# A language model block on one core: the first steps of every engine written out in an order of their own

**Profiler page.** One profiled execution on the slowest core, in us unless ns is written; L12 is line 12 of the kernel. 1 busy time (PEld: TensorE's weight loads), 2 busy tenths in 40 slices (PEclk: granted clock), 3 DMA queues, 4 the chain that ended last, 5 costly groups with the idle time before them and its releaser, 6 DMA issues. The chain is left out here.

```text
span 1038.5 us, 26004 instructions
## 1 busy us (share of the span) xinstructions
PE 986.2 (95%) x8192; PEld 823.5 (79%) x8192; DVE 758.0 (73%) x1932; ACT 709.9 (68%) x1609; POOL 764.8 (74%) x1102
## 2 busy tenths in 40 slices
PE   0579999999999999999999999999999999999998
PEld 0347888888888888888888888888888888888887
DVE  4677778778777777877877777787787677777553
ACT  2567777776767677677676767767767677777654
POOL 4656777777777777777777777777777687776655
PEclk9989999999999999999999999999999999999999
DMA  5233344444344344334443434433443343443322
GB/s 179 58 72 71 74 97 86 79 92 88 82 87 102 73 91 95 87 79 91 91 80 86 102 75 90 94 87 81 89 93 78 86 95 75 91 100 67 78 62 62
DMA packets 229031, 89.46 MB, mean 86 GB/s; under 512 B 206112, under 2 KB 224032, under 8 KB 228896
## 3 DMA queue, kind: packets, MB, share of 16 engines
q1 hardware_dynamic: 222752, 71.01, 33.5%
q0 software_dynamic: 6144, 16.79, 5.3%
HBM read 20.65 MB, written 16.78 MB: 36 GB/s over the span
## 5 line engine op out<-in xcount | busy, mean ns | idle before, releaser
L447 POOL TENSOR_TENSOR hid_l<-hid,hid_h 128x512 f16<-128x512 f32 x192 | 222.5, 1160 | 14.5 <-ACT hid_h L616 12.4
L890 DVE SCALAR_TENSOR_TENSOR hid<-ps_u,sg 128x512 f32<-128x512 f32 x192 | 131.1, 683 | 114.2 <-POOL hid_l L447 94.6
L1068 PE MATMUL ps_g<-y_t,gate_w 128*128 128x256 f16 x1536 | 199.4, 273 | 0.3 <-ACT sg L610 0.3
L1068 PE MATMUL ps_u<-y_t,up_w 128*128 128x256 f16 x1536 | 199.1, 273 | 0.0
L1099 PE MATMUL ps_d<-down_w,hid_h 128*128 128x256 f16 x768 | 178.0, 273 | 1.5 <-POOL hid_l L447 1.5
L1099 PE MATMUL ps_d<-down_w,hid_l 128*128 128x256 f16 x768 | 178.0, 273 | 0.0
L1068 PEld LDWEIGHTS ps_g<-y_t,gate_w 128*128 128x128 f16 x1536 | 150.4, 98 | 30.3 <-issue 0.5
L1068 PEld LDWEIGHTS ps_u<-y_t,up_w 128*128 128x128 f16 x1536 | 150.3, 98 | 17.1
L366 POOL DMA_INDIRECT raw<-table,idx_all x128 | 135.4, 1058 | 27.5 <-issue 15.3
L555 ACT ACTIVATE sq_junk<-ps_k 128x256 f32<-128x256 f32 x128 | 48.7, 381 | 125.0 <-PE ps_k L995 125.0
L992 PE MATMUL ps_k<-wqkv_h,x_t 128*128 128x512 f16 x256 | 98.5, 385 | 34.7 <-DMA x_t<-x_hl 34.4
(11 more groups left out here) (95 smaller groups left out, 2271.2 us busy)
## 6 DMA issues: line engine op xcount, KB each, us to landing
out<-result SPq DMA_DIRECT2D x64, 256.0 KB
raw<-table,idx_all POOLq DMA_INDIRECT x128, 3.2
x_t<-x_hl SPq DMA_TRANSPOSE x64
o_t<-o_hl SPq DMA_TRANSPOSE x64, 3.9
y_t<-y_hl SPq DMA_TRANSPOSE x64, 3.1
wqkv_f<-w_qkv SPq DMA_DIRECT2D x1, 768.0 KB, 4.3
gate_i<-w_gate SPq DMA_DIRECT2D x1, 768.0 KB, 7.5
up_i<-w_up SPq DMA_DIRECT2D x1, 768.0 KB, 9.0
```

The costliest lines, as they stand in the source:

```text
L447: pool.tensor_tensor(hid_l[:, 2 * p:2 * p + 2, :], hid[:, p, :, :], hid_h[:, 2 * p:2 * p + 2, :], ALU.subtract).then_inc(hl_done, 1)
L890: dve.scalar_tensor_tensor(hid[:, p, :, :], ps_u[:, :, :], 0.5 / INT8, sg[:, n % 2, :, :], ALU.mult, ALU.mult).then_inc(hid_done, 1)
L1068: last = pe.matmul(dst[:, j, :], w[:, c, cols], y[:, half, c, :, :].rearrange("p t d -> p (t d)"), start=(half == 0 and j == 0 and c == 0) ...
```

**Old kernel.**

- median of 3 runs: 1039.67 us (1038.92 to 1041.72)
- profiled execution, its own time: 1040.81 us
- its span in the trace: 1038.5 us
- PE busy: 986.2 us, 95%
- PEld busy: 823.5 us, 79%
- DVE busy: 758.0 us, 73%
- ACT busy: 709.9 us, 68%
- POOL busy: 764.8 us, 74%

**Computes.**

```python
# x: (128, 128) token ids; weight: (32000, 256)
# fake_quantize_tcfp8, blocks of 32 features
amax = jnp.max(jnp.abs(wb), axis=-1, keepdims=True)
scale = jnp.where(amax > 0, amax / MAX_VAL, 1.0)
q = _quant_e4m3(wb / scale) * scale          # e = clip(floor(log2|x|), -6, 8); round to 2**(e - 3)
h = jnp.take(w_q, indices, axis=0)

# attention on layernorm(h), with 16 heads of 16 features
q, k, v = jnp.split(x @ W_qkv, 3, axis=-1)
q = rmsnorm(q, qn_w)
k = rmsnorm(k, kn_w)
q = jax.nn.relu(q)                            # after split_heads
k = jax.nn.relu(k)
kv = jnp.einsum('bhnd,bhne->bhde', k, v)
out = jnp.einsum('bhnd,bhde->bhne', q, kv)
normalizer = jnp.einsum('bhnd,bhd->bhn', q, k.sum(axis=2)) + EPS_DEN
out = (out / normalizer[..., None]) @ W_out + b_out
h = h + out

# feed-forward on layernorm(h), weights are int32 times 1/127
gate = jnp.einsum('bsd,hd->bsh', x, wg)
up = jnp.einsum('bsd,hd->bsh', x, wu)
h = h + jnp.einsum('bsh,dh->bsd', jax.nn.silu(gate) * up, wd)
```

**Modification.** In each of the five engine programs a new function `opening()` lists, one by one, the functions of the first steps: steps 0 to 10 on the DMA queue of SyncE, 0 to 14 on GpSimd, 0 to 12 on ScalarE, 0 to 13 on VectorE and 0 to 11 on TensorE. The loop over steps begins behind it. Each engine does the same functions for the same groups as before over these steps, and the waits inside the functions are the same; only their order within the engine differs. The conversions of the weights, which stood at steps of the loops, are now places in these lists: on ScalarE `high_weights` comes behind `x_high(0)`, on VectorE `low_weights` behind `scale_rows(2)` and `masks` behind `stats_1(2)`, on GpSimd `sign_weights` behind `gather(2, 1)`. The lags of ScalarE and VectorE are renumbered (26 and 17 less), which leaves their repeated order as it was.

```diff
--- before.py
+++ after.py
...
+            def opening():
+                turn_x(0)
+                turn_x(1)
+                turn_o(0)
+                turn_x(2)
+                turn_x(3)
+                turn_o(1)
+                turn_y(0)
+                turn_o(2)
+                turn_x(4)
+                turn_y(1)
+                turn_x(5)
+                turn_o(3)
+                turn_y(2)
+                turn_o(4)
+                turn_x(6)
+                turn_y(3)
+                store(0)
...
+                store(2)
+                turn_y(6)
+                turn_y(7)
+
             def step(s):
                 g = s
                 if live(g):
@@ -331,7 +364,8 @@
                 if live(g):
                     turn_y(g)
 
-            for s in range(NG + 8):
+            opening()
+            for s in range(11, NG + 8):
                 step(s)
             for s in range(2):
                 sp.wait_ge(stored[s], 16 * (NG // 2))
@@ -447,6 +481,187 @@
                 pool.tensor_tensor(hid_l[:, 2 * p:2 * p + 2, :], hid[:, p, :, :], hid_h[:, 2 * p:2 * p + 2, :],
                                    ALU.subtract).then_inc(hl_done, 1)
...
+            def opening():
+                gather(0, 1)
+                gather(0, 0)
+                gather(1, 0)
+                gather(1, 1)
+                block_scale(0)
+                gather(2, 0)
+                gather(2, 1)
+                sign_weights()
+                block_scale(1)
+                variance_1(0)
+                rstd_1(0)
+                offset_1(0)
+                gather(3, 0)
+                block_scale(2)
+                x_low(0)
+                variance_1(1)
+                rstd_1(1)
+                gather(3, 1)
+                offset_1(1)
+                gather(4, 1)
+                gather(4, 0)
+                variance_1(2)
+                key_variance(0)
+                key_rstd(0)
+                block_scale(3)
+                query_eps(0)
+                x_low(1)
+                rstd_1(2)
+                gather(5, 1)
+                offset_1(2)
+                gather(5, 0)
+                block_scale(4)
+                variance_1(3)
+                x_low(2)
+                key_variance(1)
...
+            def opening():
+                magic_number(0)
+                magic_number(1)
+                norm_1(0)
+                x_high(0)
+                bias_to_psum()
+                high_weights()
+                up_weights()
+                magic_number(2)
+                key_relu(0, 0)
+                key_square(0, 0)
+                query_relu(0)
+                query_square(0)
+                key_square(0, 1)
+                key_relu(0, 1)
+                norm_1(1)
+                value(0, 0)
+                value(0, 1)
+                x_high(1)
+                magic_number(3)
+                high_out_weights()
+                o_high(0)
+                norm_1(2)
+                x_high(2)
+                key_relu(1, 0)
+                key_square(1, 0)
+                query_relu(1)
+                query_square(1)
+                key_square(1, 1)
+                key_relu(1, 1)
+                value(1, 0)
+                value(1, 1)
+                magic_number(4)
+                norm_1(3)
+                x_high(3)
+                down_weights()
+                o_high(1)
+                key_square(2, 0)
+                key_relu(2, 0)
+                key_square(2, 1)
+                key_relu(2, 1)
+                query_relu(2)
+                value(2, 0)
+                value(2, 1)
+                query_square(2)
+                norm_2(0)
+                y_high(0)
...
+                key_relu(10, 1)
+                value(10, 0)
+                o_high(9)
+
             def step(s):
-                g = s - 29
+                g = s - 3
                 if live(g):
                     value(g, 1)
-                if s == 2:
-                    high_out_weights()
-                g = s - 33
+                g = s - 7
                 if live(g):
                     gate_silu(g, 2)
-                g = s - 29
+                g = s - 3
                 if live(g):
                     query_relu(g)
                     query_square(g)
-                g = s - 33
+                g = s - 7
                 if live(g):
                     hidden_high(g, 0)
-                g = s - 31
+                g = s - 5
                 if live(g):
                     norm_2(g)
                     y_high(g)
-                g = s - 32
+                g = s - 6
                 if live(g):
                     gate_silu(g, 0)
-                g = s - 33
+                g = s - 7
                 if live(g):
                     hidden_high(g, 1)
-                if s == 27:
-                    bias_to_psum()
-                if s == 30:
-                    up_weights()
-                g = s - 26
+                g = s
                 if live(g):
                     magic_number(g)
-                if s == 31:
-                    down_weights()
...
+            def opening():
+                block_max(0)
+                block_inverse(0)
+                scale_rows(0)
+                shift_rows(0)
+                grid_rows(0)
+                row_values(0)
+                stats_1(0)
+                block_max(1)
+                moments_1(0)
+                block_inverse(1)
+                minus_mean_1(0)
+                scale_rows(1)
+                block_max(2)
+                shift_rows(1)
+                grid_rows(1)
+                row_values(1)
+                stats_1(1)
+                block_inverse(2)
+                scale_rows(2)
+                low_weights()
+                shift_rows(2)
+                moments_1(1)
+                grid_rows(2)
+                row_values(2)
+                minus_mean_1(1)
+                stats_1(2)
+                masks()
+                add_bias(0)
+                moments_1(2)
+                query_sum(0)
+                block_max(3)
+                query_var(0)
+                minus_mean_1(2)
+                block_inverse(3)
+                scale_rows(3)
+                kv_out(0)
+                shift_rows(3)
+                grid_rows(3)
+                denominator(0)
+                inverse_den(0)
+                normalise(0)
+                row_values(3)
+                o_low(0)
+                stats_1(3)
+                block_max(4)
+                low_out_weights()
+                moments_1(3)
+                query_sum(1)
+                block_inverse(4)
+                residual_1(0)
+                minus_mean_1(3)
+                query_var(1)
+                add_bias(1)
+                scale_rows(4)
+                kv_out(1)
+                stats_2(0)
+                shift_rows(4)
+                denominator(1)
+                grid_rows(4)
...
+            def opening():
+                project_kv(0, 0)
+                project_q(0)
+                project_kv(0, 1)
+                query_sums(0)
+                kv_product(0, 0)
+                kv_product(0, 1)
+                attend(0, 0)
+                attend(0, 1)
+                project_kv(1, 0)
+                project_q(1)
+                project_kv(1, 1)
+                project_out(0)
+                query_sums(1)
+                kv_product(1, 0)
+                kv_product(1, 1)
+                attend(1, 0)
+                attend(1, 1)
+                project_kv(2, 0)
+                project_kv(2, 1)
+                project_q(2)
+                kv_product(2, 0)
+                kv_product(2, 1)
+                query_sums(2)
+                project_out(1)
+                project_kv(3, 0)
+                project_kv(3, 1)
+                attend(2, 0)
+                attend(2, 1)
+                project_q(3)
+                kv_product(3, 0)
+                gate(0, 0)
+                up(0, 0)
+                kv_product(3, 1)
+                query_sums(3)
+                gate(0, 1)
+                up(0, 1)
+                gate(0, 2)
+                project_out(2)
+                project_kv(4, 0)
+                project_kv(4, 1)
+                attend(3, 0)
+                attend(3, 1)
+                project_q(4)
+                up(0, 2)
+                down(0, 0)
...
-            for s in range(NG + 6):
+            opening()
+            for s in range(12, NG + 6):
                 step(s)
```

More of the change, by code:

```diff
@@ L448, in hidden_low @@
                                    ALU.subtract).then_inc(hl_done, 1)
+            def opening():
[34 more added lines that the diff above has]
+                key_variance(1)
+                key_rstd(1)
+                rstd_1(3)
+                offset_1(3)
+                gather(6, 0)
+                query_eps(1)
+                x_low(3)
+                variance_2(0)
+                key_variance(2)
+                key_rstd(2)
```

(347 more changed lines are left out.)

331 lines of the change are left out of this document (293 added, 38 removed).

**After the run.** The edit saved 1.3% of the run time.

The changed kernel takes 1025.78 us (median of 4 runs, 1025.45 to 1026.67) against 1039.34 us of the kernel before on the same chip (median of 4 runs, 1038.92 to 1041.72). The ratio is 0.9866, with a 95% interval of 0.9849 to 0.9883: 1.3% faster. The profiled execution took 1025.45 us, with a span of 1023.7 us, 14.8 us less than the span before.

What follows compares the result with a forecast made beforehand. The prediction took TensorE to bound the kernel from 104 us on, so only what lies ahead could change. Start 10, ramp 5 and clock 1 sum to 16 us gained, giving 1023.5 us, range 1015 to 1031.

Steps and rivals of the forecast that it cites:

- The start: Ahead of TensorE's first matmul: block_max(0) can begin at about 7.7 us, first matmul at about 24 instead of 34.4; 10 us gained.
- The 1 us charged for `sign_weights`: GpSimd: weights land at 11.6 us, sign_weights holds it 2.9 us between block_scale(0) and variance_1(0), costing about 1 us.
- waits of 3.8 and 2.2 us: VectorE before the change: waits while doing masks and low weights first, so its first block maximum begins at 16.9 us.
- The ramp: TensorE's 12.6 us of gaps between first matmul and 104 us: new order closes a third to a half, 5 us.
- the three waits that it named: TensorE, groups 1 to 3: waiting for q_sum, turned o and the issue ahead of project_q fills the rest of every 13 us.
- the loop over the PSUM tile of the queries: In the ramp, a loop through ps_q (quantise, project, square, sum) adds up to some 9 us.
- The clock: TensorE's clock ahead of 104 us, averaging 0.87 and 0.93 in two stretches, was to give back 1 us.
- The other side: Gathers queue behind weight loads, engines wait across, unsettled pipeline reaches repeated steps; early start lost, 1046 us; slower 0.03.

**Why the prediction was nearly right, and what it got wrong.**

**Main cause.** Of the 13.6 us gained (1039.34 to 1025.78 us), about two thirds are the start. With nothing but the conversions of the weights moved behind the quantisation of the first group, the kernel took 1030.85 us against 1039.67, 8.8 us less, and its first matmul began at 24.95 us instead of 34.41. The rest is the order of the ramp: with the conversions back at their old places and all else in the new order it took 1033.47 us, 6.2 us less, 2.0 of which were again an earlier first matmul (32.4 us) and do not add to the 8.8. From about 104 us on TensorE hardly waits (26.00 of 26 us busy from 104 to 130 us and 400.00 of 400 us from 400 to 800, in both kernels), so every microsecond by which it starts earlier or waits less ahead of that reaches the end.

**The start (forecast 10 us).** In the traces of the two kernels the first matmul begins at 34.41 and 25.24 us, 9.2 us apart. The forecast of about 24 us was 1.2 us too early: it put the issue of the first transpose at about 20 us, and it was at 21.4. Two terms were too small. The 1 us charged for `sign_weights` (GpSimd's conversion of the attention weights) was 1.6: it waited for the weights until 12.8 us where the forecast had them at 11.6, and `variance_1(0)`, whose input was ready at 14.1 us, stood behind it and `block_scale(1)` and began at 15.7. The second term was put at nothing. VectorE waited 2.4 us for the rows of group 2, so `block_max(2)` began at 19.04 us; on GpSimd `block_scale(2)` waited for it, and `x_low(0)` stood behind that and began at 20.2 us, though its input from ScalarE was ready at 19.35. The low weights, behind the same wait of VectorE, were the last thing that the first matmul needed, at 25.2 us.

**Its reading of what held the start was incomplete.** It named VectorE's masks and low weights with their waits of 3.8 and 2.2 us, and took the new place of `sign_weights` on GpSimd only as a cost. With the conversions moved on VectorE and ScalarE and `sign_weights` left at its old place, the first block maximum began at 7.7 us, and the kernel still took 1039.59 us against 1039.67. GpSimd stood waiting for the weights until 11.7 us and worked on them until 14.2, did two gathers, and gave the scale at 16.6 us; VectorE waited 8.5 us for it. Two engines held the same chain in parallel, and freeing VectorE alone gave nothing. The Trainium skill, "Perfetto Trace Analysis", section "Tensor Engine Instruction (MATMUL, LD_WEIGHTS)", says that ScalarE, VectorE and GpSimd are strictly first in, first out. By that rule, the trace agrees: no later function of GpSimd passed `sign_weights` in its wait of 6.2 us.

**The ramp (forecast 5 us).** TensorE's gaps behind its first matmul went from 12.6 to 8.0 us, 4.6 us less: the size was right. It is a balance, though, which the forecast did not draw: the three waits that it named (for the sums of the squared queries, for the transposed attention output, and for the issue ahead of `project_q`) fell from 10.7 to 1.2 us, and others, which it did not name, rose from 1.9 to 6.8 us. The largest are now one for the issue ahead of `kv_product` (2.8 us, 0.9 before) and one of `attend` for VectorE's `kv_out` (1.8 us, none before). That the gain came about through the loop over the PSUM tile of the queries was only argued, and no run shows it. In the new order `project_q` of group 3 follows that of group 2 by 9.8 us instead of 12.9 and group 2 follows group 1 by 11.6 instead of 13.3, but group 1 follows group 0 by 13.5 instead of 11.1. Putting VectorE's two quantising functions `shift_rows` and `grid_rows` ahead of `residual_1` in four steps, on top of the moved conversions, gained nothing (ratio to before 0.9921 against 0.9920). Cutting the written-out lists off at 49 us and at 70 us gave 0.9897 and 0.9881, against 0.9866 for the whole, with gaps of 11.6, 9.4 and 8.0 us, and 13.3 us with the conversions alone. These are ratios to the time before, and the gain grows with the length of the lists. Neighbours in this series have overlapping intervals; its two ends do not. Whether all engines' orders are needed, and which matters most, stays open: no run took the new order on one engine alone, apart from that one position on VectorE.

**The clock (forecast 1 us): not shown.** In the two traces TensorE's total busy time fell from 986.2 to 985.0 us, 1.2 us, for the same 8192 matmuls, and the granted clock stood at 0.87 and 0.93 in two stretches of 26 us before and at 0.87 in only one after. But the clock differs as much between executions of one kernel. Of 31 executions of the kernel before that were timed beside the experiments, 12 had a mean granted clock of 0.995 and took 1040.16 to 1041.84 us, and 19 had 0.997 or 0.998 and took 1038.11 to 1040.25 us. The traced one had 0.995. The four executions of the changed kernel had 0.995 or 0.996, no more than before, so no gain from the clock is seen over the executions. The medians, 13.6 us apart, fit the start and the gaps alone (9.2 + 4.6 = 13.8 us). The two traces, whose spans are 14.8 us apart, fit the sum with the busy time (15.0 us); the profiled execution of before took 1040.81 us, 1.5 us more than the median of 1039.34. So of the 16 us forecast the start gave 9.2 of its 10 and the ramp 4.6 of its 5, and the clock's 1 us is not seen.

**The other side did not come.** It was that gathers queue behind the weight loads and that an unsettled pipeline is handed to the repeated steps. The first half exists and is small: the first seven gathers land 4.8 us after their issue (median, 8.2 at most), where the first seven of before took 2.9 (6.0 at most), and the attention weights land 5.4 us after theirs instead of 4.3. The second is not seen: TensorE is busy for 25.99 of 26 us from 78 to 104 us.

**What to carry to other kernels.**

When engines run fixed lists, write down, for the first output, everything that stands ahead of its chain on every engine, and move all of it at once; in this kernel moving it on VectorE and ScalarE gained nothing, and moving it on GpSimd as well 8.8 us. Here the weight conversions, which wait for a load, did best behind the first work that can run without the weights. Where the middle of a kernel keeps its bounding engine busy throughout, the gain ends at the start and the ramp: here it was 13.6 us, where TensorE had been idle for 47 us ahead of 104 us.

**What the runs showed of the hardware.**

Gathers and weight loads issued together took longer, both of them. In the start of the changed kernel `gather(2)` is issued at 10.0 and 11.3 us, amid the weight loads, and its block maximum can begin only at 19.04 us. The view of the gathers in the first 20 us ends with:

```profile
DMA to landing us min/median/max: 2.7/4.8/8.2
```

The loads show it too. With the conversions moved on VectorE and ScalarE alone, GpSimd stands at `sign_weights` from 5.5 to 14.2 us and issues no gather. With `sign_weights` moved as well it issues four there, at 5.8, 7.0, 10.0 and 11.3 us. The load of the gate weights, issued at 8.7 us, took from issue to landing, in this order:

```profile
gate_i<-w_gate SPq DMA_DIRECT2D x1, 768.0 KB, 7.5
```

```profile
gate_i<-w_gate SPq DMA_DIRECT2D x1, 768.0 KB, 9.0
```

TensorE's granted clock fell more than once in a ramp with gaps. Granted clock and busy time of chosen stretches, of the changed kernel and then of the kernel before:

```profile
25.00:29.20 4.20, 3.96 (x13) 1.91 (x14) 4.17 (x14) 0.75 (x3) 2.73 (x5) 1.00 0.05 12
29.20:38.50 9.30, 5.54 (x33) 3.89 (x31) 5.57 (x16) 5.35 (x13) 7.36 (x12) 0.87 0.31 71
38.50:42.90 4.40, 4.19 (x14) 2.09 (x15) 3.51 (x9) 2.96 (x7) 1.67 (x4) 0.50 0.48 108
42.90:52.00 9.10, 7.67 (x53) 5.43 (x51) 6.23 (x16) 6.42 (x13) 5.34 (x8) 1.00 0.22 46
```

```profile
54.80:58.00 3.20, 3.12 (x14) 2.11 (x15) 0.88 (x2) 2.15 (x4) 2.62 (x3) 0.50 0.14 41
...
68.30:71.60 3.30, 3.30 (x15) 1.76 (x13) 1.81 (x4) 2.75 (x4) 2.92 (x6) 0.51 0.35 66
...
82.00:86.00 4.00, 3.84 (x21) 2.86 (x22) 1.75 (x3) 3.02 (x6) 3.59 (x7) 0.57 0.44 68
```

In the stretches at 0.50 the clock is at 1.2 GHz, at 1.00 it is at 2.4 GHz. Before, three stretches of 3 to 4 us run near the lower level, each at or just behind the end of a gap (1.3 us ahead of 54.9 us, 0.9 ahead of 67.8 and 1.8 ahead of 82.2); after, one longer stretch does. It begins at about 36.2 us, in the middle of matmuls (the clock reads 1.00 up to 36 us and 0.50 from 36.5 us) and ahead of the gap of 1.4 us that ends at 38.7 us. Ahead of the fall stand gaps of 0.6, 1.1 and 1.0 us, which end at 31.8, 33.5 and 35.6 us. Other gaps of such a size are not followed by a fall (0.9 us ahead of 49.1 us in the changed kernel), so the size of the last gap alone does not tell. The very first matmuls are slow too: in the changed kernel a matmul of 512 columns starts every 0.43 us from 25.2 us and every 0.22 us from 29.8 us, though the granted clock reads 1.00 from 25 to 29.2 us. The Trainium skill, "TensorE: Matmul & The Clock Gate", section "What's actually happening", states that the array is at 1.2 GHz after being idle. By that rule, the matmul spacing at the start agrees, and the recorded clock of that stretch does not show it.
